# Two cross-attention blocks on one core: the order of the first transfers, and four heads' weights on another engine

### Which function is being tuned?

```python
# block 0: 32 query heads of 8, 8 key/value heads
q = x @ Wq + bq;  k = ctx @ Wk + bk;  v = ctx @ Wv + bv
attn = softmax(einsum(q, k) / sqrt(8) + mask)
x = layernorm(einsum(attn, v) @ Wo + bo + x) * gamma + beta
# block 1: two cross-attentions with 16 heads of 128, then an MLP
for i in (1, 2):
    h = layernorm(x)
    q, k, v = h @ wq + bq, ctx @ wk + bk, ctx @ wv + bv
    k, v = concat(k, bias_k), concat(v, bias_v)      # 65 keys
    x = x + softmax(q k^T / sqrt(128)) v @ wo + bo
h = layernorm(x)
x = x + gelu(h @ w_fc1 + b_fc1) @ w_fc2 + b_fc2
```

### Which lines change?

The key columns of block 0's weights have a transfer of their own, the first in ScalarE's queue, and a semaphore of their own. The first part of xT moves from ScalarE's queue into SyncE's, third there; the mask is split into its first tile and the rest, and head 1 comes up behind head 0. The warm-up products go from twelve to eight, and the value product of the context goes ahead of the first transposes. In attention, four of the sixteen heads (`DH` to `H`) are multiplied by the reciprocal on ScalarE, one head at a time, and TensorE waits for these before a tile's second four transposes.

```diff
+DH = H - 4
-WARM_UPS = 12
+WARM_UPS = 8
...
             sp.dma_start(ctxT[:], ctxT_d).then_inc(ctx_in, 16)
-            sp.dma_start(w0[:, :, 0:D + KVH * HD], w0_d[:, :, 0:D + KVH * HD]).then_inc(w0_in, 16)
+            sp.dma_start(w0[:, :, 0:D], w0_d[:, :, 0:D]).then_inc(w0_in, 16)
+            sp.dma_start(xT[:, :, 0:S], xT_d[:, :, 0:S]).then_inc(xt0_in, 16)
             sp.dma_start(ring[0][:], heads_d[0, :, 0:W_MAT]).then_inc(w_in[0], 16)
-            sp.dma_start(mask[:], mask_d).then_inc(mask_in, 16)
+            sp.dma_start(mask[:, 0:1], mask_d[:, 0:1]).then_inc(mask0_in, 16)
+            sp.dma_start(ring[1][:], heads_d[1, :, 0:W_MAT]).then_inc(w_in[1], 16)
             sp.dma_start(w0[:, :, D + KVH * HD:], w0_d[:, :, D + KVH * HD:]).then_inc(w0v_in, 16)
             sp.dma_start(ident[:], ident_d).then_inc(ident_in, 16)
             sp.dma_start(rows[:, 4 * D:], ...).then_inc(bv_in, 16)
-            sp.dma_start(ring[1][:], heads_d[1, :, 0:W_MAT]).then_inc(w_in[1], 16)
+            sp.dma_start(mask[:, 1:], mask_d[:, 1:]).then_inc(mask_in, 16)
...
         def _(act):
+            act.dma_start(w0[:, :, D:D + KVH * HD], w0_d[:, :, D:D + KVH * HD]).then_inc(w0k_in, 16)
             act.dma_start(cols0[:], cols0_d).then_inc(const_in, 16)
             act.dma_start(blockmask[:], blockmask_d).then_inc(const_in, 16)
-            act.dma_start(xT[:, :, 0:S], xT_d[:, :, 0:S]).then_inc(xt0_in, 16)
...
+            def tail_weights(n):
+                act.wait_ge(rs_done, n + 1)
+                act.wait_ge(pT_mm, 2 * n)
+                for h in range(DH, H):
+                    nc.scalar.mul(pm[:, h, :], px[:, h, 0:S2], rs[:, h:h + 1]).then_inc(tail_pm, 1)
...
                             exp1(n + p)
+                            tail_weights(n + p)
                         if last and p == 0 and layer + 1 == LAYERS:
                             hTm_copies(0)
                         pT_copy(n + p, 0)
...
         def _(dve):
-            dve.wait_ge(w0_in, 16)
+            dve.wait_ge(w0k_in, 16)
...
+                if not first:
+                    dve.wait_ge(tail_pm, (H - DH) * (n - layer - 1))
                 nc.vector.tensor_tensor(px[:], sx[:], mx[:]..., ALU.subtract).then_inc(sub_done, 1)
...
-                nc.vector.tensor_tensor(pm[:], px[:, :, 0:S2], rs[:]..., ALU.mult).then_inc(pm_done, 1)
+                nc.vector.tensor_tensor(pm[:, 0:DH], px[:, 0:DH, 0:S2], rs[:, 0:DH]..., ALU.mult).then_inc(pm_done, 1)
...
-            pe.wait_ge(w0_in, 16)
             pe.wait_ge(wkrep_done, DC)
...
             pe.wait_ge(kT_out, 2)
+            context_values()
             turn0(0, 0, 0)
-            context_values()
...
                 half_turn(n, 0)
+                pe.wait_ge(tail_pm, (H - DH) * (n - layer))
                 half_turn(n, 1)
```

More of the change, by code:

```diff
@@ L247, in build @@
         ident_in, bv_in, ln_in = (sem(n) for n in ("ident_in", "bv_in", "ln_in"))
-        ctx_in, w0_in, w0v_in, x_in, xt0_in, xt_in, mask_in, const_in, rows_in, mlp_in = (
-            sem(n) for n in ("ctx_in", "w0_in", "w0v_in", "x_in", "xt0_in", "xt_in", "mask_in", "const_in", "rows_in", "mlp_in"))
+        ctx_in, w0k_in, w0_in, w0v_in, x_in, xt0_in, xt_in, mask0_in, mask_in, const_in, rows_in, mlp_in = (
+            sem(n) for n in ("ctx_in", "w0k_in", "w0_in", "w0v_in", "x_in", "xt0_in", "xt_in", "mask0_in", "mask_in", "const_in",
+                             "rows_in", "mlp_in"))
         out_done = sem("out_done")
@@ L290, in build @@
             sem(n) for n in ("half_mm", "half_sx", "half_mx", "half_sub", "half_exp", "half_sm", "half_rs", "half_pm"))
+        tail_pm = sem("tail_pm")
         pT_mm, pT_out, o_mm, x_done = (sem(n) for n in ("pT_mm", "pT_out", "o_mm", "x_done"))
@@ L925, in batch_normal @@
                                             ALU.subtract, ALU.mult).then_inc(m_done, 1)
-            dve.wait_ge(mask_in, 16)
+            dve.wait_ge(mask0_in, 16)
             def half0(p, c):
@@ L1016, in divide @@
                 nc.vector.tensor_tensor(pm[:, h, :], px[:, h, 0:S2], rs[:, h].unsqueeze(2)
-                                        .to_broadcast([P, HP, S2]), ALU.mult).then_inc(done, 1)
+                                        .to_broadcast([P, h.stop - h.start, S2]), ALU.mult).then_inc(done, 1)
             def add_bqk(h, layer, half, done):
@@ L1104, in _ @@
                     .then_inc(v0_out, 1)
+            dve.wait_ge(mask_in, 16)
             for c in range(DC):
@@ L1117, in _, with scores_out @@
             tile0(B - 1, 1, last=True)
-            def scores_out(n, b):
+            def scores_out(n, b, layer, first):
                 dve.wait_ge(s_mm, n + 1)
@@ L1142, in weights @@
                     dve.wait_ge(pT_mm, 2 * n)
-                nc.vector.tensor_tensor(pm[:], px[:, :, 0:S2], rs[:].unsqueeze(2).to_broadcast([P, H, S2]),
+                nc.vector.tensor_tensor(pm[:, 0:DH], px[:, 0:DH, 0:S2], rs[:, 0:DH].unsqueeze(2).to_broadcast([P, DH, S2]),
                                         ALU.mult).then_inc(pm_done, 1)
@@ L1193, in pair @@
                             batch_moments(1)
-                        scores_out(n, b)
+                        scores_out(n, b, layer, first)
                         if first:
@@ L1210, in pair @@
                             divide(slice(0, HP), half_pm)
-                            divide(slice(HP, H), pm_done)
+                            divide(slice(HP, DH), pm_done)
                             x_add(n - 1, i - 1)
@@ L1339, in q0 @@
                 if i is None:
+                    pe.wait_ge(w0_in, 16)
                     pe.wait_ge(xt0_in, 16)
@@ L1648, in bias_row, with weights_turn @@
                 mm(out_bias_ps, ones[:], bias_acc[:]).then_inc(out_bias_mm, 1)
-            def weights_turn(n):
+            def weights_turn(n, layer):
                 pe.wait_ge(pm_done, n + 1)
                 half_turn(n, 0)
+                pe.wait_ge(tail_pm, (H - DH) * (n - layer))
                 half_turn(n, 1)
@@ L1735, in pair @@
                             pe.wait_ge(pm_done, n + p + 1)
+                            pe.wait_ge(tail_pm, (H - DH) * (n + p - layer))
                             half_turn(n + p, 1)
                         else:
-                            weights_turn(n + p)
+                            weights_turn(n + p, layer)
                         if not mlp:
```

### What did one profiled run look like?

How to read it: one execution, slowest core, us unless ns; L and a number is a source line. 1 busy time by engine, 2 the same in 40 slices (tenths; PEclk the granted TensorE clock), 3 DMA queues, 4 the chain that set the end, 5 groups by cost and what they waited for, 6 DMA issues and landing times.

```text
span 369.8 us, 6437 instructions
## 1 busy us (share of the span) xinstructions
PE 356.7 (96%) x2164; PEld 277.8 (75%) x2164; DVE 271.0 (73%) x437; ACT 190.6 (52%) x358; POOL 78.2 (21%) x154
## 2 busy tenths in 40 slices
PE   7899999999999999999999999999999999999996
PEld 7678878878877666666688889875567666779896
DVE  1696975985988798889983666657888999584451
ACT  2457777767767542333357777754343327444220
POOL 1040413414314205221110100000111143416000
PEclk9999999999999999999999999999999999999999
DMA  7981431431410523200002576601000000000001
GB/s 226 351 214 40 157 84 48 141 92 51 118 55 0 179 107 118 112 0 0 0 14 71 149 225 175 199 27 57 0 3 0 0 0 2 1 0 30 28 2 57
DMA packets 19479, 28.97 MB, mean 78 GB/s; under 512 B 6112, under 2 KB 14976, under 8 KB 19072
## 3 DMA queue, kind: packets, MB, share of 16 engines
q1 hardware_dynamic: 18368, 28.35, 24.2%
q10 hardware_dynamic: 1088, 0.31, 0.4%
HBM read 27.58 MB, written 1.08 MB: 78 GB/s over the span
## 4 chain that ended last, share of the span: by engine, by line
PE 69%; DVE 16%; ACT 5%; issue 4%; DMA 3%; POOL 2%; DVEq 0%; SPq 0%; POOLq 0%; ACTq 0%
PE bank L1313 24%; PE s_banks L1313 20%; PE s_banks L1318 4%; PE s_banks L1320 4%; PE s_banks L1319 4%; PE bank L1381 3%; PE bank L1641 2%; PE bank L1319 2%; PE bank L1320 2%; PE bank L1318 2%; DVE mx L1127 2%; DVE sx L1123 2%; DVE sm L1134 2%; ACT pxm L749 1%; DMA w<-in_w_dram 1%
## 5 line engine op out<-in xcount | busy, mean ns | idle before, releaser
L1313 PE MATMUL bank<-VW,pT 128*128 128x256 f32 (+1 forms) x256 | 59.6, 385 | 2.4 <-ACT pT L755 1.2
L1313 PE MATMUL s_banks<-AC,hT 128*128 (+1 forms) x124 | 56.2, 594 | 0.5 <-ACT hT L660 0.5
L1313 PEld LDWEIGHTS bank<-VW,pT 128*128 128x128 f32 x256 | 47.2, 190 | 12.0 <-ACT pT L755 2.4
L755 ACT COPY pT<-bank 128x512 f32<-128x512 f32 x32 | 17.5, 589 | 57.6 <-PE bank L1641 57.5
L1313 PEld LDWEIGHTS s_banks<-AC,hT 128*128 128x128 f32 x124 | 23.1, 190 | 23.1 <-issue 21.7
L438 POOL TENSOR_TENSOR ve<-mv,eps 128x1 f32<-128x1 f32 x20 | 4.0, 200 | 159.2 <-DVE mv L894 159.2
L1313 PE MATMUL s_banks<-ctxT,ring 128*128 128x256 f32 x144 | 35.1, 384 | 0.0
L1313 PE MATMUL bank<-ring,vT 128*128 128x256 f32 x128 | 33.1, 383 | 0.5
L1313 PEld LDWEIGHTS s_banks<-ctxT,ring 128*128 128x128 f32 x144 | 26.2, 190 | 5.0 <-issue 2.0
L943 DVE TENSOR_TENSOR scores_sb<-s_banks,mask 128x1024 f32<-128x1024 f32 x16 | 19.5, 1220 | 12.5 <-PE s_banks L1313 12.5
L653 ACT COPY VW<-bank 64x512 f32 (+1 forms) x32 | 18.6, 582 | 17.1 <-PE bank L1313 16.9
(11 more groups left out here) (167 smaller groups left out, 809.1 us busy)
## 6 DMA issues: line engine op xcount, KB each, us to landing
ring<-in_heads_dram SPq DMA_DIRECT2D x20, 512.0 KB, 3.5
ring<-in_heads_dram SPq DMA_DIRECT2D x24, 256.0 KB, 3.0
BQ<-key_terms SPq DMA_DIRECT2D x8, 512.0 KB, 3.7
fc<-in_fc_dram SPq DMA_DIRECT2D x2, 1024.0 KB, 6.0
X<-in_x_tok_dram SPq DMA_DIRECT2D x1, 1024.0 KB, 11.1
out_dram<-X SPq DMA_DIRECT2D x8, 128.0 KB, 2.0
xT<-in_xT_dram SPq DMA_DIRECT2D x1, 768.0 KB, 11.8
w<-in_w_dram SPq DMA_DIRECT2D x2, 320.0 KB, 6.0
```

The source lines that it names most:

```text
L1313: return nc.tensor.matmul(out, lhsT, rhs, start=(k == 0), stop=(k == n - 1), **kw)
```

### What were the times without the change?

| what | value |
|---|---|
| median of three runs | 371.75 us (371.7 to 373.83) |
| the profiled execution | 371.61 us, its span 369.8 us |
| PE (TensorE) busy | 356.7 us, 96% of the span |
| DVE (VectorE) busy | 271.0 us, 73% |
| ACT (ScalarE) busy | 190.6 us, 52% |
| PE busy from 0 to 24 us | 19.99 us, of which 4.97 us the twelve warm-up products that begin at 0.99 |
| PE busy from 40 to 118 us | 77.22 us of 78.00 |
| PE busy from 140 to 170 us (attention, layer 0) | 28.80 us of 30.00 |
| PE busy from 302 to 322 us (end of attention, layer 1) | 18.45 us of 20.00 |
| transfers in the first 30 us | 7.67 MB, mean 256 GB/s |

### What happened to the run time?

The kernel now needs 1.0% less time.

| | before | after |
|---|---|---|
| median | 371.9 us (371.7 to 373.83, 4 runs) | 368.6 us (367.42 to 368.7, 4 runs) |
| ratio | | 0.9895, 95% interval 0.9862 to 0.9929 |
| span of the profiled execution | 369.8 us | 366.8 us |
| PE busy from 0 to 24 us | 19.99 us | 21.74 us |
| PE busy from 140 to 170 us | 28.80 us | 29.20 us |

The account below looks back on a forecast made before the run. The prediction took TensorE to be full from the opening to 118 us and mostly full in attention. Opening -2.6, VectorE's relief -0.6 and late MLP copies +1.1 summed to -2.1 us: 369.6 us, range 368.0 to 371.2.

Parts of the forecast that it names:

- attention's sum: Attention up to the MLP's entry: -0.6 us from VectorE's smaller multiplication, +1.1 us from ScalarE's later copies.
- The odds on more than 1%: Whole kernel: faster by over 1% was given 0.12, within 1% 0.83, slower by over 1% 0.05.
- The opening is worth 2.6 us: Opening: keys sent ahead start TensorE near 4.5 instead of 7.06; with the value product's move, -2.6 us stays.
- two thirds of twelve's 4.97: Opening: eight warm-ups were sized at two thirds of the 4.97 us of twelve, ending just before a start near 4.5.
- The value product of the context, moved into TensorE's wait for the first exponential, brings 0.2 us: Opening: the context's value product fills TensorE's wait for the first exponential, another 0.2 us gained.
- VectorE's relief gains 0.6 us in a few tiles of attention: Attention, both layers: VectorE's multiplication shrinks by 0.3 us, counting only where TensorE waited for it; -0.6 us in all.
- The late copies at the MLP cost 1.1 us: MLP entry: ScalarE's hTm copies wait for the reciprocal and four multiplications, so values start about 1.1 us later.
- The rival that four multiplications of 0.4 us each hold the second transposes of every tile: Attention: ScalarE's multiplications hold the second transposes in all fourteen full tiles by 0.3 us; with late xT, 374 us.
- Its other half, a late xT: Opening, same rival: xT comes so late that 1.5 us of the opening is lost.

### Why the prediction had the direction right and attention's sum wrong

The main cause of the measured outcome is the opening: in the profiles the products of the second round of heads (the weights' products for the next two heads) start 2.28 us earlier than before, at 25.90 after 28.18, and TensorE is nearly full from there on, so that this lead reaches the end. With the opening alone the kernel took 370.14 us against 372.0; its profile, where a late transfer had cut the lead, kept 1.00 us of it at that round and 1.27 us at the MLP. The rest is the relief of VectorE in attention: 0.7 us of the spans' 3.0, and with the four heads' weights alone the kernel took 371.12 us against 372.0.

The step that failed is attention's sum. The forecast set a gain of 0.6 us for VectorE's relief against a loss of 1.1 us for ScalarE's late copies at the entry to the MLP, together a loss of 0.5 us; with this part alone the kernel was 0.9 us faster.

- The forecast was 369.6 us, 2.1 us faster, in a range of 368.0 to 371.2. The kernel took 368.6 us, 3.3 us faster; a second measurement gave 368.76 us against 371.88 (0.9916). The median lies in the range; the first ratio, 0.9895 (0.9862 to 0.9929), times the 371.75 us of the kernel before would be 367.8 us, just below it. The odds on more than 1%, put at 0.12, were too low for a result that lies on that line.
- "The opening is worth 2.6 us" was right as a mechanism and 0.3 us too large in the profile. The first part of xT was there at 6.13, near 6 as forecast. That the first product began at 4.57, where 4.5 was forecast, is in part luck: the context, which was to land last, was there at 3.4, the keys landed at 3.65 and were spread by 4.15, and what TensorE was still busy with were its own eight warm-ups, which took 3.79 us and not two thirds of twelve's 4.97. The passes were mis-sized too: the forecast carried the short passes of the kernel before over to the earlier start. In the changed kernel's profile the eight passes of the first product started about 0.43 us apart, until about 6.4 us, and not 0.22, so that the first scores came 1.6 us earlier and not 2.4. In the profile of the kernel with the value product put back, the passes were short at once and the scores came 2.2 us earlier (9.12 after 11.32).
- "The value product of the context, moved into TensorE's wait for the first exponential, brings 0.2 us" was too small: with that product alone put back, the stretch from the first scores to the second round grew from 16.19 to 16.87 us, back to the 16.86 of the kernel before. It is 0.7 us, or 0.9 against the 16.00 of the changed kernel's second run.
- "VectorE's relief gains 0.6 us in a few tiles of attention" was mis-sized. With the weights alone, the lead over the kernel before grew from 0.08 us ahead of attention to 1.14 us by the last loop tile and 1.26 us by the transposes ahead of the MLP. The waits for the multiplication itself, the only ones that the forecast counted, gave 0.76 us of it: 0.22 where TensorE had waited 0.64 us (it waited 0.43), 0.27 where it had waited 0.30 (now nothing), and 0.27 between the two halves of layer 0's last tile. Waits that were not counted gave the rest: 0.21 us where TensorE had waited for X, the tokens that the layer adds to, in layer 0, 0.12 us at the normalised tokens ahead of the MLP, 0.13 us at a copy of VW, and steps below 0.1 us; 0.17 us was lost again between the layers. The wait at the copy of VW (0.15 us before) is also absent with the opening alone, and was 0.31 us in the changed kernel's first profile, so that its 0.13 us isn't shown to be the relief's.
- "The late copies at the MLP cost 1.1 us" is the term that failed most. They cost 0.94 us at the values (the last product of attention ahead of the MLP), close to the forecast, but only 0.5 us at the MLP's later products. With the copies put back ahead of the multiplications, TensorE got 0.94 us at the values, then waited 0.33 us for GpSimd's low parts (what is left of the MLP's input when its rounded copy is taken off), as in the kernel before, and kept 0.5 us. The delay moves the third tile's low part out from beside VectorE's subtraction of the maxima: in the three profiles with early copies it began inside that subtraction, took 1.62 to 1.63 us, and TensorE waited; in the five with late copies it began in the subtraction's last 0.1 us, took 0.72 to 0.73 us, and TensorE did not wait. I took a delay at one step for a delay of the end, without asking what else it would move.
- Together attention was forecast at +0.5 us and came to -0.7 in the spans (3.0 less 2.28): 1.2 us more, less the 0.3 us that the opening fell short, makes the 0.9 us between the forecast's 2.1 and the spans' 3.0.
- The rival that four multiplications of 0.4 us each hold the second transposes of every tile fell: the four took 1.07 us together, beside VectorE's 0.96, and the transposes of the loop tiles show no wait for them. Its 374 us was also not what its terms give: fourteen times 0.3 us and 1.5 us on top of the sum's -2.1 make 375.4. Its other half, a late xT, showed mainly in another place: not the first part, which held the query product in the changed kernel's second run alone (0.82 us), but the rest of it, which held TensorE by 1.07 us with the opening alone.

### What carries over to other kernels?

When the opening gets shorter, the next transfer in the queue that nobody waited for becomes the limit: list for each what it had to spare, and put transfers in the order of need well beyond the first. A delay read at one step is only a cost of the end if it reaches the end: follow it to the next wait for another engine, and see what it moves beside what, before adding it to the sum. Small savings on an engine that paces the entry to each stage add up there, although in the full loop they bring nothing: with the four heads' weights alone the lead went from 0.54 to 0.60 us through the loop tiles of layer 0, and grew at its two ends.

### What was not expected of the hardware?

TensorE's passes were long at the start of every profile and became short at times from about 4.3 to 6.8 us, in two profiles of one kernel at about 6.5 and 4.3. The groups by form of the same product of eight passes (busy us, mean ns), first the changed kernel and then the same kernel run once more:

```profile
L1329 PE MATMUL s_banks<-ctxT,wk_rep 128*128 128x256 f32 x8 | 2.8, 521 | 0.0
```

```profile
L1329 PE MATMUL s_banks<-ctxT,wk_rep 128*128 128x256 f32 x8 | 1.9, 379 | 0.0
```

The passes' spacings of 0.43 and 0.22 us stand close to two to one, as the two clock levels, 1.2 and 2.4 GHz, do, though the granted clock's column shows 1.00 in both stretches; TensorE had run its warm-ups without a pause from 0.99 us in both. The Trainium skill ("TensorE: Matmul & The Clock Gate", Part 1) says that the point of this transition varies between runs of one kernel. These two profiles agree. With twelve warm-ups it came at about 4.3 and 5.2 us in two profiles, with eight at 4.3 to 6.8 in six. The eight warm-ups instead of twelve are therefore not shown to have made it later, nor is that ruled out. It didn't always cost anything: in the second profile the product was done early, and the query product then waited 0.82 us for xT.

The same transfers landed at different times too: the rest of xT took 11.6 us from its issue in the changed kernel's profile, 10.9 when that kernel ran once more, and 12.55 with the opening alone, where its order in the queue was the same. Before, the product that needs it stood at 25.35 and a landing ahead of that held nothing; after, it stands near 22.9 and can be held by over 1 us, as it was, at 24.1, in two of the five profiles of kernels with this queue order. How often that happens in the timed runs stays open, and why the landing varies too.

GpSimd's head columns (L510 before) took 1.20 us beside VectorE's multiplication of sixteen heads, and 0.93 us beside the one of twelve, in the same place of layer 0; the X addition that they delay paced the first tile there. GpSimd's low parts at the MLP show the same more sharply: six of them, in the three profiles with early copies, began inside a multiplication or subtraction of VectorE, and each ended 0.58 to 0.60 us after that had ended, having taken 0.98 to 1.63 us; begun beside VectorE's search for maxima, such a part took 0.73. That this is contention between the two engines fits these rows, but no run took either engine's work away.
